# Plain fp32 products and four-deep buffers in the experts stage of a two-layer decoder

## The edit

The splits and their buffers go, each product becomes one matmul of fp32 operands, and weights, gathered rows, outputs and index lists get four buffers (`DEPTH`) in place of two; the loop runs over four experts a round. TensorE's order of work by expert stays. The waits follow the new depth: a weight buffer is free once the expert that used it four before is done, and rows are gathered up to four experts ahead. The additions to the table still follow one another (`ACCS = 1`).

```diff
+DEPTH = 4
+ACCS = 1
...
-        w_gu = [sb(f"w_gu{s}", [P, NC, 2 * F]) for s in range(2)]
-        w_dn = [sb(f"w_dn{s}", [P, NF, D]) for s in range(2)]
-        gu_parts = [[sb(f"gu_part{s}{part}", [P, NC, 2 * F]) for part in range(2)] for s in range(2)]
...
-        rows = [sb(f"rows{s}", [P, NJ, XW]) for s in range(2)]
+        w_gu = [sb(f"w_gu{s}", [P, NC, 2 * F]) for s in range(DEPTH)]
+        w_dn = [sb(f"w_dn{s}", [P, NF, D]) for s in range(DEPTH)]
+        rows = [sb(f"rows{s}", [P, NJ, XW]) for s in range(DEPTH)]
+        rowsT = [sb(f"rowsT{s}", [P, NC, CAP]) for s in range(2)]
...
-                TERMS = ((0, 0), (0, 1), (1, 0))
-                def product(out, left, right, first, last):
-                    for k, (a, b) in enumerate(TERMS):
-                        mm = pe.matmul(out, left(a).bitcast(F32R), right(b).bitcast(F32R),
-                                       start=(first and k == 0), stop=(last and k == len(TERMS) - 1))
-                    return mm
...
-                            mm = product(bank[5 + j][:, :], lambda a: hid_parts[s][a][:, f, j * P:(j + 1) * P],
-                                         lambda b: dn_parts[s][b][:, f, :], f == 0, f == NF - 1)
+                            mm = pe.matmul(bank[5 + j][:, :], hid[s % 2][:, f, j * P:(j + 1) * P], w_dn[s][:, f, :],
+                                           start=(f == 0), stop=(f == NF - 1))
...
-                    pe.wait_ge(gu_low, e * 2 + 2)
-                    pe.wait_ge(t_low, e * NJ + NJ)
+                    pe.wait_ge(gu_in[s], i * 32 + 32)
+                    pe.wait_ge(t_out, e * NJ + NJ)
...
-                                mm = product(bank[2 + f][:, half * CAP:(half + 1) * CAP],
-                                             lambda a: gu_parts[s][a][:, c, at:at + P],
-                                             lambda b: rowsT_parts[s][b][:, c, :], c == 0, c == NC - 1)
+                                mm = pe.matmul(bank[2 + f][:, half * CAP:(half + 1) * CAP], w_gu[s][:, c, at:at + P],
+                                               rowsT[s % 2][:, c, :], start=(c == 0), stop=(c == NC - 1))
...
-                    act.activation(dn_parts[s][0][:, :, :].bitcast(F32R), w_dn[s][:, :, :], ACT.Copy).then_inc(dn_high, 1)
...
-                    dve.wait_ge(dn_high, e + 1)
-                    low([part[:, :, :] for part in dn_parts[s]], w_dn[s][:, :, :]).then_inc(dn_low, 1)
...
-                    for f in range(NF):
-                        pool.wait_ge(hid_high, e * NF + f + 1)
-                        pool.tensor_tensor(hid_parts[s][1][:, f, :].bitcast(F32R), hid[s][:, f, :],
-                                           hid_parts[s][0][:, f, :], ALU.subtract).then_inc(hid_low, 1)
```

More of the change, by code:

```diff
@@ L813, in constants @@
     return cst
+DEPTH = 4
+ACCS = 1
+ACC_NAMES = ("acc",)
 def experts_stage(nc, A, scr, cst):
@@ L834, in experts_stage @@
         bank = [ctx.enter_context(nc.psum_tensor(f"moe_bank{i}", [P, 512], FP32)) for i in range(8)]
-        NI = E // 2
+        ROUNDS = E // DEPTH
         lists = sb("lists", [P, P])
         listsT = sb("listsT", [P, E * NJ])
-        w_gu = [sb(f"w_gu{s}", [P, NC, 2 * F]) for s in range(2)]
-        w_dn = [sb(f"w_dn{s}", [P, NF, D]) for s in range(2)]
-        gu_parts = [[sb(f"gu_part{s}{part}", [P, NC, 2 * F]) for part in range(2)] for s in range(2)]
-        dn_parts = [[sb(f"dn_part{s}{part}", [P, NF, D]) for part in range(2)] for s in range(2)]
@@ L843, in experts_stage @@
-        rowsT_parts = [[sb(f"rowsT_part{s}{part}", [P, NC, CAP]) for part in range(2)] for s in range(2)]
-        hid_parts = [[sb(f"hid_part{s}{part}", [P, NF, CAP]) for part in range(2)] for s in range(2)]
-        rows = [sb(f"rows{s}", [P, NJ, XW]) for s in range(2)]
+        w_gu = [sb(f"w_gu{s}", [P, NC, 2 * F]) for s in range(DEPTH)]
+        w_dn = [sb(f"w_dn{s}", [P, NF, D]) for s in range(DEPTH)]
+        rows = [sb(f"rows{s}", [P, NJ, XW]) for s in range(DEPTH)]
+        rowsT = [sb(f"rowsT{s}", [P, NC, CAP]) for s in range(2)]
@@ L846, in experts_stage @@
         hid = [sb(f"hid{s}", [P, NF, CAP]) for s in range(2)]
[L847 to L850, removed]
+        y = [sb(f"y{s}", [P, NJ, D]) for s in range(DEPTH)]
+        gidx = [sb(f"gidx{s}", [P, NJ], I32) for s in range(DEPTH)]
+        sidx = [sb(f"sidx{s}", [P, NJ], I32) for s in range(DEPTH)]
@@ L852, in experts_stage @@
+        wcur = [sb(f"wcur{s}", [P, NJ]) for s in range(DEPTH)]
         lists_in, lists_t, lists_out = sem("lists_in"), sem("lists_t"), sem("lists_out")
-        gu_in = [sem(f"gu_in{s}") for s in range(2)]
-        dn_in = [sem(f"dn_in{s}") for s in range(2)]
+        gu_in = [sem(f"gu_in{s}") for s in range(DEPTH)]
+        dn_in = [sem(f"dn_in{s}") for s in range(DEPTH)]
         gidx_ready, sidx_ready = sem("gidx_ready"), sem("sidx_ready")
-        gathered = [nc.alloc_semaphore(f"moe_gathered{s}") for s in range(2)]
@@ L858, in experts_stage @@
[L858 to L861, removed]
+        gathered = [nc.alloc_semaphore(f"moe_gathered{s}") for s in range(DEPTH)]
+        t_full, t_out = sem("t_full"), sem("t_out")
         w_taken = sem("w_taken")
@@ L864, in experts_stage @@
         tanh_done, hid_mid, hid_done = sem("tanh_done"), sem("hid_mid"), sem("hid_done")
-        hid_high, hid_low = sem("hid_high"), sem("hid_low")
         dn_full = sem("dn_full")
@@ L868, in experts_stage @@
         may_move = sem("may_move")
-        added = nc.alloc_semaphore("moe_added")
+        added = [nc.alloc_semaphore(f"moe_added{a}") for a in range(ACCS)]
         with nc.Block() as block:
@@ L887, in _, with over_experts @@
                 dve.wait_ge(lists_out, 1)
-        def over_pairs(eng, step):
-            for s in range(2):
+        def over_experts(eng, step):
+            for s in range(DEPTH):
                 step(s, s, 0, True, False)
[L893 to L897, removed]
+            with eng.Fori(1, ROUNDS - 1) as i:
+                for s in range(DEPTH):
+                    step(i * DEPTH + s, s, i, False, False)
+            for s in range(DEPTH):
+                step(E - DEPTH + s, s, ROUNDS - 1, False, True)
         with nc.Block() as block:
@@ L903, in step @@
                     if not first:
-                        sp.wait_ge(gu_low, e * 2 - 2)
+                        sp.wait_ge(gu_full, e * NF - (DEPTH - 1) * NF)
                     sp.dma_start(w_gu[s][:, :, 0:F], A["w_gate"][e].rearrange("(c p) n -> p c n", p=P)).then_inc(gu_in[s], 16)
@@ L907, in step @@
                     if not first:
-                        sp.wait_ge(dn_low, e - 1)
+                        sp.wait_ge(dn_full, e * NJ - (DEPTH - 1) * NJ)
                     sp.dma_start(w_dn[s][:, :, :], A["w_down"][e].rearrange("(c p) n -> p c n", p=P)).then_inc(dn_in[s], 16)
-                over_pairs(sp, step)
+                over_experts(sp, step)
             @block.tensor
             def _(pe):
-                TERMS = ((0, 0), (0, 1), (1, 0))
-                def product(out, left, right, first, last):
-                    for k, (a, b) in enumerate(TERMS):
-                        mm = pe.matmul(out, left(a).bitcast(F32R), right(b).bitcast(F32R),
-                                       start=(first and k == 0), stop=(last and k == len(TERMS) - 1))
-                    return mm
                 def transposes(e, s, i, start=False):
@@ L927, in transposes @@
                         if not start:
-                            pe.wait_ge(t_low, e * NJ - NJ + j + 1)
+                            pe.wait_ge(t_out, e * NJ - NJ + j + 1)
                         for c in range(NC):
@@ L931, in transposes, with down @@
                         mm.then_inc(t_full, 1)
-                def down(e, s, start=False):
-                    pe.wait_ge(dn_low, e + 1)
-                    pe.wait_ge(hid_low, e * NF + NF)
+                def down(e, s, i, start=False):
+                    pe.wait_ge(dn_in[s], i * 16 + 16)
+                    pe.wait_ge(hid_done, e * NF + NF)
                     for j in range(NJ):
@@ L952, in step, with turn @@
                             for c in range(NC):
-                                mm = product(bank[2 + f][:, half * CAP:(half + 1) * CAP],
-                                             lambda a: gu_parts[s][a][:, c, at:at + P],
-                                             lambda b: rowsT_parts[s][b][:, c, :], c == 0, c == NC - 1)
+                                mm = pe.matmul(bank[2 + f][:, half * CAP:(half + 1) * CAP], w_gu[s][:, c, at:at + P],
+                                               rowsT[s % 2][:, c, :], start=(c == 0), stop=(c == NC - 1))
                         mm.then_inc(gu_full, 1)
-                    if not (last and s == 1):
-                        transposes(e + 1, 1 - s, i + s)
+                    if not (last and s == DEPTH - 1):
+                        transposes(e + 1, (s + 1) % DEPTH, i + (s + 1) // DEPTH)
                     if not (first and s == 0):
```

(99 more changed lines are left out.)

## What the kernel has to compute

```python
x_buf = jnp.zeros((E * C + 1, x.shape[1]), x.dtype).at[idx].set(x[tok])   # E = 64, C = 256
xb = x_buf[:E * C].reshape(E, C, -1)                                      # 512 features
g = jnp.einsum('ecd,edf->ecf', xb, w_gate)                                # f: 384
u = jnp.einsum('ecd,edf->ecf', xb, w_up)
h = jax.nn.silu(g) * u
y = jnp.einsum('ecf,efd->ecd', h, w_down).reshape(E * C, -1)
safe = jnp.where(valid, idx, 0)
contrib = y[safe] * (flat_w * valid.astype(flat_w.dtype))[:, None]
routed = jax.ops.segment_sum(contrib, tok, num_segments=T)
```

## Baseline

| | |
|---|---|
| time, median of 3 runs | 5398.35 us (5391.53 to 5403.63) |
| span of the profiled execution, first to last instruction | 5422.3 us |
| granted TensorE clock over the span, share of full speed | 0.909 |
| first transposes of the experts stage | 1955.60 us |
| last output scaled in it, start | 2944.49 us |
| busy in the span: PE, DVE, ACT, POOL | 78%, 59%, 39%, 41% |

### One profiled run, no edit

One profiled execution on the slowest core, in us unless ns is written; L12 is line 12 of the kernel. 1 busy time (PEld: TensorE's weight loads), 2 busy tenths in 40 slices (PEclk: granted clock), 3 DMA queues, 4 the chain that ended last, 5 costly groups with the idle time before them and its releaser, 6 DMA issues. The chain is left out here.

```text
span 5422.3 us, 63777 instructions
## 1 busy us (share of the span) xinstructions
PE 4228.4 (78%) x19489; PEld 2564.7 (47%) x19489; DVE 3207.4 (59%) x7520; ACT 2089.9 (39%) x4560; POOL 2243.3 (41%) x1833
## 2 busy tenths in 40 slices
PE   5878778787787659999996877878778787747666
PEld 2444434444344348888885434444344443423222
DVE  6475574655747346666664545555455554549788
ACT  2332324324243235555553525445254452521111
POOL 1433334343243446666664425334153351523343
PEclk8988999899998879999998999989999899978777
DMA  2000000000000058887876212212112121130100
GB/s 78 9 27 17 26 27 8 27 13 30 27 8 27 9 157 231 231 230 224 228 227 168 70 52 50 70 28 78 54 49 71 28 77 54 40 130 14 55 37 19
DMA packets 247636, 406.86 MB, mean 75 GB/s; under 512 B 49755, under 2 KB 115483, under 8 KB 247427
## 3 DMA queue, kind: packets, MB, share of 16 engines
q1 hardware_dynamic: 209538, 332.95, 19.8%
q0 software_dynamic: 37888, 71.49, 5.9%
HBM read 255.13 MB, written 82.07 MB: 62 GB/s over the span
## 5 line engine op out<-in xcount | busy, mean ns | idle before, releaser
L1529 POOL TENSOR_TENSOR l_probs<-l_probs,l_rsum 128x1024 f32<-128x1024 f32 x256 | 484.5, 1895 | 366.6 <-DVE l_rsum L1482 364.6
L919 PE MATMUL moe_bank<-moe_rowsT_part,moe_gu_part 128*128 128x256 f32 x4608 | 572.3, 285 | 12.9 <-DVE moe_rowsT_part L1028 7.7
L919 PEld LDWEIGHTS moe_bank<-moe_rowsT_part,moe_gu_part 128*128 128x128 f32 x4608 | 562.5, 193 | 31.1 <-issue 29.8
L472 POOL TENSOR_TENSOR l_probs<-l_probs,l_rsum 128x256 f32<-128x256 f32 (+3 forms) x256 | 318.8, 1255 | 296.1 <-DVE l_rsum L427 296.1
L381 PE MATMUL l_bank<-l_kpad,l_qT 128*128 128x128 f32 (+3 forms) x1024 | 330.8, 453 | 139.1 <-PEq L742 139.1
L1475 DVE TENSOR_REDUCE l_nmax<-l_psum 128x2 f32<-128x1024 f32 x256 | 313.1, 1223 | 177.7 <-PE l_psum L1435 175.3
L1504 ACT ACTIVATE l_probs<-l_psum,l_nmax 128x512 f32<-128x512 f32 x512 | 347.7, 685 | 164.9 <-DVE l_nmax L1475 162.8
L447 ACT ACTIVATE l_probs<-l_probs,l_nmax 128x384 f32<-128x384 f32 (+3 forms) x512 | 282.8, 553 | 294.8 <-DVE l_nmax L420 294.8
L420 DVE CUSTOM_DVE_ANT_0 l_probs<-l_bank,l_bias 128x384 f32<-128x384 f32 (+3 forms) x512 | 230.8, 488 | 221.9 <-PE l_bank L381 221.7
L919 PE MATMUL moe_bank<-moe_dn_part,moe_hid_part 128*128 128x512 f32 x1152 | 283.6, 400 | 67.4 <-POOL moe_hid_part L1106 59.7
L1464 PE MATMUL l_psum<-cst_ident,l_probs 128*128 128x128 f32 x2048 | 296.8, 282 | 49.6 <-ACT l_pT L1514 41.6
(11 more groups left out here) (256 smaller groups left out, 8590.4 us busy)
## 6 DMA issues: line engine op xcount, KB each, us to landing
moe_w_gu<-in_w_gate SPq DMA_DIRECT2D x64, 768.0 KB, 10.6
moe_w_gu<-in_w_up SPq DMA_DIRECT2D x64, 768.0 KB, 12.3
moe_w_dn<-in_w_down SPq DMA_DIRECT2D x64, 768.0 KB, 6.7
l_q_stack<-l_q_high SPq DMA_DIRECT2D x256, 64.0 KB, 2.0
l_k_stack<-l_k_high SPq DMA_DIRECT2D x256, 64.0 KB, 2.0
l_k_stack<-l_k_low SPq DMA_DIRECT2D x256, 64.0 KB, 2.0
l_q_stack<-l_q_low SPq DMA_DIRECT2D x256, 64.0 KB, 2.0
scratch_rows<-l_x2w SPq DMA_DIRECT2D x8, 1152.0 KB, 4.7
```

What stands on the lines that cost most here:

```text
L472: pool.tensor_tensor(pr, pr, rsum[:, n % 4, :].rearrange("p (h a) -> p h a", a=1) .to_broadcast([P, 2, width(t)]), ALU.mult).then_inc(prob ...
L919: mm = pe.matmul(out, left(a).bitcast(F32R), right(b).bitcast(F32R), start=(first and k == 0), stop=(last and k == len(TERMS) - 1))
L1529: pool.tensor_tensor(pr, pr, rsum[:, n % DEEP, :].rearrange("p (h a) -> p h a", a=1) .to_broadcast([P, 2, S]), ALU.mult).then_inc(probs_re ...
```

## Measured

Slower: a run takes 1.3% more time than it did.

| | before | after |
|---|---|---|
| time, median | 5400.69 us (5391.53 to 5403.63) | 5469.83 us (5467.69 to 5476.69) |
| span of the profiled execution | 5422.3 us | 5475.1 us |
| experts stage, first transposes to start of the last scaled output | 988.9 us | 1053.6 us |
| instructions on TensorE | 19489 | 17569 |
| busy in the span: PE, DVE, ACT, POOL | 78%, 59%, 39%, 41% | 80%, 50%, 32%, 35% |

The changed kernel is slower: ratio 1.0131, 95% interval 1.0117 to 1.0145, which is 69 us. The stage that was changed is 64.7 us longer (1947.4 to 3001.0 us, against 1955.6 to 2944.5). Spans must be compared with care here: the profiled execution of before reached this stage 8.2 us later than that of after, through code that is the same, so the stage's own length is the better measure.

A forecast was written before the change was run, and what follows sets the result against it. TensorE was taken as the bound: 16.4 us an expert, 1050 us for 64, about 1056 us with start and tail, 67 us over 989, nothing else changing. Forecast 5466 us, 8 in 10 between 5445 and 5492.

The forecast's parts named there:

- Two records a call: Experts' matmuls: each plain fp32 call leaves two records, 0.215 us each at 256 columns; 48 and 12 records an expert.
- the prediction's own rival: Experts stage: two records a call double count, TensorE needs 8.7 us, DMA bounds, end near 5190 us; faster: chance 0.04.
- Its old prices: Kernel before, per expert on TensorE: gate and up 8.9 us, down 4.4 us, against 10.3 and 5.15 after.
- The transfers fit beneath, and nothing else holds TensorE: Changed experts stage: 11.6 us of DMA an expert fits under 16.4 us of TensorE, and nothing should make it wait.
- The stage: Experts stage after the change: 64 experts 1050 us, with start and tail about 1056 us, 67 us more than 989.
- TensorE sets the pace: Experts stage before: TensorE busy 183.91 of 200 us, near 14.9 us an expert, only about 1 us of it waiting.
- the splits' price in the steady state: Experts stage before: splits run on other engines under matmuls, costing only TensorE's wait for GpSimd's low part, about 1 us.
- Deeper buffers don't shorten matmuls: Changed experts stage: the added buffer depth does not reduce the 67 us the stage was to lose.
- The price of the other side: Experts stage if plain calls were cheaper: DMA's 11.6 us an expert (0.78 of 14.9) bounds it, kernel ending near 5190 us.

## Review

### Why the prediction was right, and where it was off

**The main cause of the measured outcome is that one plain fp32 call costs TensorE more than three fp32r calls**, fp32r being the operand type of the old kernel's split products. An expert's gate and up take 10.36 us in place of 8.63, its down 5.15 in place of 4.22, and with the transposes 16.39 us in place of 13.64: 176 us over 64 experts. It was shown from both sides. With the old kernel's three calls replaced by one plain call and nothing else, the time rose from 5400.8 to 5462.3 us. With three fp32r calls on one fixed tile of weights put into the changed kernel's structure it fell from 5469.8 to 5286.8 us. The Trainium skill's page "FP8 and Floating Point Precision", section "TensorE Precision Notes", says that true fp32 takes "4 passes through PE array". The traces do not show the passes, only two records a call, but the price fits: a plain call of 256 columns took 10.36 / 24 = 0.43 us, an fp32r call 8.63 / 72 = 0.12 us, so one plain call cost 3.6 fp32r calls, near four.

**Two records a call: right, and it decided the sign.** The prediction counted 32 records for 16 plain calls in the second layer and priced 48 and 12 records for an expert at 0.215 and 0.43 us, 16.4 us with transposes. The changed kernel shows 48 and 12 records and 16.39 us. Taken as one record a call, the same rows would, by the prediction's own rival, have promised 5190 us, a gain of some 208 us. Its old prices, 8.9 and 4.4 us for gate and up and down, were lengths of records; by the distance between starts they were 8.63 and 4.21. They do not enter its sum.

**The transfers fit beneath, and nothing else holds TensorE: right.** In the changed kernel TensorE was busy 200.00 of 200 us. With three of four chunks of gate and up left out, the stage fell from 1053.6 to 675 us, so no other bound was near.

**The stage: 1056 us foretold, 1053.6 measured; the whole 5466 us foretold, 5469.8 measured.** The stage grew by 64.7 us where 67 were worked out; the remaining 4 us of the whole are less than the spread of the runs of the kernel before (12 us).

**"TensorE sets the pace" of the kernel before: not right.** It needed 13.64 us an expert and went at 15.2; the prediction's 14.9 was its own estimate, and the first and last gate and up, 957.55 us apart over 63 steps, give 15.2. Two loops held it: from the issue of the scatter (the addition to the table) to its landing, to the index lists, to the next gathers and scatter; and from GpSimd's low parts to down, to the outputs, to the scatter's issue. Making the gather's list ahead of the scatter's, which loosens the first alone, gave 21 us in the stage (967.9 us), cutting the low parts alone nothing (988.6 us), and the kernel with neither loop, but with three fp32r calls, 110.7 us (878.2 us). The prediction put the splits' price in the steady state at about 1 us of waiting an expert; TensorE stood unused for 15.2 - 13.64 = 1.6 us. This did not spoil the sum, which started from the measured 989 us and went to a TensorE-bound stage, whatever had bound the old one.

**"Deeper buffers don't shorten matmuls": right for this kernel, and too narrow.** Two buffers of weights in place of four left the changed kernel's stage at 1054.3 us. But the structure as a whole, without the splits and four deep, removed the loops, and with the old number of matmuls it paid 110.7 us. The change is the sum of a gain of 111 us and a loss of 175 us. How the 111 us split between the missing splits and the deeper rows, outputs and lists was not tried. With rows two deep the new order of the loop could not run: by the code, the outputs of an expert come behind the transposes of the expert two further on, whose rows GpSimd would gather only after scattering these outputs.

**The price of the other side: off.** The prediction let the DMA engines bound an expert at 11.6 us, their busy share times the pace. With a quarter of gate and up an expert took 10.5 us for the same transfers, so the bound is lower; whether it was the transfers or the additions, one after another, that set the 10.5 us is open. Its 5190 us does not follow from its own terms either: 64 experts at 11.6 us are 742 us, 247 less than 989, which leads to about 5151 us, and a few more with start and tail.

### What to carry to other kernels

Before replacing several cheap matmuls by one of another type, find the new type elsewhere in the same profile, count its records against the calls in the code, and take the distance between starts as its price: here one plain fp32 call was 3.6 fp32r calls. A change that removes work from side engines and adds work to TensorE must be summed in two parts; what the side engines give back is limited to TensorE's own idle time, and that idle time is to be explained as a loop, since cutting one of two loops of equal length gives little. When two parts of a change pull apart, run each alone: here the structure gained 111 us and the arithmetic lost 175. That does not make the structure a kernel: three fp32r calls need the splits that it drops, and how much of the 111 us stays with the splits in place was not measured.

### What the runs showed of the hardware that was not expected

The busy share of the DMA engines times the pace is not a floor. In the changed kernel it was 0.71 at 213 GB/s, 11.6 us an expert; in the kernel with a quarter of gate and up it read 1.02 to 1.06 at 316 to 337 GB/s, and an expert took 10.5 us for the same transfers. A share can thus read over 1 and is not a measure of the room that is left. The 10.5 us bound the floor from above; whether they are the floor is open.

VectorE's subtraction for the weights was slowed by GpSimd's. Its lines in the kernel before and in the one with the low parts cut (min, median and max ns):

```profile
L1028 DVE TENSOR_TENSOR moe_gu_part<-moe_w_gu,moe_gu_part x128: 1749/2209/4171, 1955.3 to 2911.0; 128x1536 fp32r<-128x1536 f32 x128
```

```profile
L1037 DVE TENSOR_TENSOR moe_gu_part<-moe_w_gu,moe_gu_part x128: 1752/1759/1846, 1932.8 to 2891.0; 128x1536 fp32r<-128x1536 f32 x128
```

The same instruction took 2209 ns in the median beside GpSimd's subtractions of 256 rows, and 1759 ns with these cut to 8 rows. The kernel before with its products as plain fp32 calls shows both in one expert, beside GpSimd's subtractions and behind them:

```profile
2404.87 4.28 POOL L1104 TENSOR_TENSOR moe_hid_part<-moe_hid,moe_hid_part 128x256 fp32r<-128x256 f32 x3
2405.60 2.29 DVE L1026 TENSOR_TENSOR moe_gu_part<-moe_w_gu,moe_gu_part 128x1536 fp32r<-128x1536 f32 x1 [0.50 <-ACT moe_gu_part L990]
...
2408.98 1.79 DVE L1026 TENSOR_TENSOR moe_gu_part<-moe_w_gu,moe_gu_part 128x1536 fp32r<-128x1536 f32 x1 [0.29 <-ACT moe_gu_part L990]
```

The Trainium skill's page "SBUF — State Buffer", section "SBUF: two separate sides", says that a VectorE instruction with two SBUF inputs and a GpSimd instruction that reads SBUF take a shared port pair in turn; the two medians, and the 2.29 and 1.79 us, agree with that.

The first stage, with the same code in all kernels, ended at different times: the experts' lists were transposed at 1945.0 us in the profile of before, at 1935.6 us after, and from 1922.4 to 1924.6 us in the six others. The granted clock differs with them: in the profile of before it was 0.88 from 400 to 600 us and 0.90 from 1600 to 1800, in that of after 0.89 from 1400 to 1600, against 0.93 in the same windows of the six others. What lowered it is not shown.
